# A two-layer graph network on one core: SyncE gathers 16 of the 392 node tiles row by row, and ScalarE issues the fill of the sums' table

## The chip, the cores and the metric

The kernel runs on one core of a Trainium2 chip. The metric is the device time of one launch in microseconds (us); the times shown are of three runs, and one more execution was profiled.

## The reference: what is computed

There are N = 100,000 nodes with D = 48 features each, and E = 25,000 edges, sorted by destination. Each edge has a source node, a destination node, 32 attributes and a weight.

```
h   = relu(layernorm(x))                                  # no learned scale or shift
x   = x + relu(segment_sum(weight * (h @ w)[src], dst) + b)
h   = relu(layernorm(x))
msg = relu(concat(h[dst], h[src], edge_attr) @ W1 + b1) @ W2 + b2
x   = x + segment_sum(msg, dst)
```

So layer one gathers rows of x by source, multiplies by w and sums by destination; layer two gathers rows of the new x by source and by destination, runs a small two-layer network on each edge (128 inputs, 128 hidden, 48 outputs), and sums by destination again. All is float32.

## The kernel before

The edges are padded to 25,088 and cut into NG = 49 groups of GT = 4 tiles of P = 128 edges, so NT = 196 tiles. A tile is one edge per partition.

The work has three stages.

In the **first stage** (phase 0 in the code) GpSimd (POOL in the profile) issues one indirect DMA for each tile that gathers x[src] into `cat[:, i, to_src]`. For each group VectorE (DVE) centres the rows (`centre`, line 275 and 276: a sum, then x minus its mean into `xc`), ScalarE (ACT) squares them (line 370), DVE sums the squares (line 281), ACT takes the root (line 374), and DVE makes the weighted rows `wh` (line 288). TensorE (PE) has spread the group's 512 destinations over all partitions (`spread`, line 440), DVE compares them with each tile's own destinations (line 293) and finds which edge is the first of its destination (line 304), PE sums the rows of equal destination by a product with that 0/1 matrix (line 446), ACT copies the sums out (line 379), PE multiplies them by w, and ACT copies the totals out (line 383, `tot_all`). POOL then adds the group's four tiles of totals to the table `agg` in memory with four indirect DMAs that add (line 202). Edges that aren't the first of their destination are sent to spare rows. The table `agg` has first to be filled with the bias b: 28 DMAs of 672 KB and one for the spare rows (lines 146 and 147), and one for the spare rows of `out` (line 148). SyncE (SP) issues them.

In the **middle stage** (phase 1) POOL gathers agg[src], while SP loads x and agg in 28 pieces, ACT and DVE make the new x, and SP stores it to `x1` and to `out`.

In the **last stage** (phase 2) POOL gathers x1[dst] into `cat[:, i, to_dst]`, DVE and ACT normalise, PE runs the edge network, and the sums by destination are added to `out` like those of the first stage. Here a group's totals are made while the next group is worked on.

What sets the order around the change:

- Each engine works through its own list in order. POOL's list (`interleaved`) gathers AHEAD1 = 14 groups in the first stage (AHEAD3 = 8 in the last), and then alternates: about three gathers of later groups, then the four adds of one group. The adds of group g wait for its totals and for the landing of all adds of the groups before.
- The gathers count up on IN_FLIGHT = 8 semaphores in turn. Before the first gather of group s, POOL waits until DVE has centred group s - 8 (`wait(pool, centred, seq - IN_FLIGHT + 1)`).
- DVE takes the groups in order, and `wait_gathered` stands ahead of each.
- ACT's list begins with `square(0)` and `root(0)`; then, for each group, sums, totals, and square and root of the next.
- SP's list: five small loads, the fill, four small loads, then one load of edge attributes (64 KB) for each of the 49 groups, each behind `centred`; in the middle stage the loads and stores of the pieces; then nothing until the end.

Of the kernel before, what the change touches and what calls it, by code (L numbers as in the profile page):

```python
# [4 lines left out]
N, D, E = 100000, 48, 25000  # L5
DE, HID = 32, 128
P = 128
GT = 4
GE = GT * P
NG = -(-E // GE)  # L10
NT = NG * GT
CHUNK = 28
ROWS = -(-N // (P * CHUNK)) * CHUNK
NPAD = ROWS * P
SPARE = GE
TABLE = NPAD + SPARE
NC = ROWS // CHUNK
EPS = 1e-5

IN_FLIGHT = 8  # L20
DENSE_SLOTS = 5
DENSE_AHEAD = 3
AHEAD1, AHEAD3 = 14, 8
PIECE = CHUNK * D // 3


def gnn_kernel(nc, x, ids, dst_rows, ew, ea, w, b, w1, b1, w2, b2, out):
    f32, i32, bf16 = mybir.dt.float32, mybir.dt.int32, mybir.dt.bfloat16
# [11 lines left out]
    with ExitStack() as ctx:  # L40
        def sb(name, shape, dt=f32):
            return ctx.enter_context(nc.sbuf_tensor(name, shape, dt))

        def sem(name):
            return ctx.enter_context(nc.semaphore(name))

        def sems(name, n):
            return [sem(f"{name}{i}") for i in range(n)]
# [20 lines left out]
        dst_col = sb("dst_col", [P, NT])  # L69
        offset = sb("offset", [P, NT])  # L70
        row_all = sb("row_all", [P, NT], i32)
        lines_i = sb("lines_i", [NG, GE], i32)
        lines = sb("lines", [NG, GE])

# [31 lines left out]
        bias_loaded, ids_loaded, lines_loaded = sem("bias_loaded"), sem("ids_loaded"), sem("lines_loaded")  # L106
        weights_loaded, consts_loaded, ea_loaded = sem("weights_loaded"), sem("consts_loaded"), sem("ea_loaded")
        bias_filled, filled, out_spare_filled = sem("bias_filled"), sem("filled"), sem("out_spare_filled")
        step = sem("step")
        consts_ready = sem("consts_ready")  # L110
        gathered = sems("gathered", IN_FLIGHT)
# [10 lines left out]
        def wait(eng, s, value):  # L122
            if value > 0:
                eng.wait_ge(s, value)

        def tiles_of(g):
            return slice(g * GT, (g + 1) * GT)

        def wait_dense_stored(eng, stored):
            for s in range(DENSE_SLOTS):  # L130
                eng.wait_ge(stored[s], 16 * len(range(s, NC, DENSE_SLOTS)))

        dense_at = [1 + c * (NG - 3) // NC for c in range(NC)]

        block = ctx.enter_context(nc.Block())

        @block.sync
        def _(sp):
            sp.dma_start(b_sb[:, :], b.partition_broadcast(P)).then_inc(bias_loaded, 16)
            sp.dma_start(ids_all[:, :, :, :].rearrange("p g k t -> p (g k t)"), ids).then_inc(ids_loaded, 16)  # L140
            sp.dma_start(lines_i[:, :], dst_rows.rearrange("(g n) -> g n", n=GE)).then_inc(lines_loaded, 16)
            sp.dma_start(weight_all[:, :], ew).then_inc(weights_loaded, 16)
            sp.dma_start(w_sb[:, :], w).then_inc(weights_loaded, 16)
            sp.wait_ge(bias_filled, 1)
            for c in range(NC):
                sp.dma_start(agg_v[:, bass.ts(c, CHUNK * D)], bias_rows[:, :]).then_inc(filled, 16)
            sp.dma_start(agg_spare, bias_rows[:, 0:SPARE // P * D]).then_inc(filled, 16)
            sp.dma_start(out_spare, bias_rows[:, 0:SPARE // P * D]).then_inc(out_spare_filled, 16)
            sp.dma_start(b2_sb[:, :], b2.partition_broadcast(P)).then_inc(consts_loaded, 16)
            sp.dma_start(w1_sb[:, :], w1).then_inc(consts_loaded, 16)  # L150
            sp.dma_start(w2_sb[:, :], w2).then_inc(consts_loaded, 16)
            sp.dma_start(b1_sb[:, :], b1.rearrange("(h a) -> h a", a=1)).then_inc(consts_loaded, 16)
            for g in range(NG):
                wait(sp, centred, g)
                sp.dma_start(cat[:, tiles_of(g), 2 * D:], ea[:, tiles_of(g), :]).then_inc(ea_loaded, 16)

            def load(c):
                s = c % DENSE_SLOTS
                for k, rows in ((0, x_v), (1, agg_v)):
                    sp.dma_start(dense[:, s, k, :], rows[:, bass.ts(c, CHUNK * D)]).then_inc(dense_loaded[s], 16)  # L160

            sp.wait_ge(added1, 16 * NT)
            for c in range(DENSE_AHEAD):
                load(c)
            for c in range(NC):
                s = c % DENSE_SLOTS
                sp.wait_ge(dense_done, c + 1)
                sp.dma_start(x1_v[:, bass.ts(c, CHUNK * D)], dense[:, s, 0, :]).then_inc(x1_stored[s], 16)
                sp.dma_start(out_v[:, bass.ts(c, CHUNK * D)], dense[:, s, 0, :]).then_inc(out_stored[s], 16)
                nxt = c + DENSE_AHEAD  # L170
                if nxt < NC:
                    wait(sp, x1_stored[nxt % DENSE_SLOTS], 16 * (nxt // DENSE_SLOTS))
                    wait(sp, out_stored[nxt % DENSE_SLOTS], 16 * (nxt // DENSE_SLOTS))
                    load(nxt)
            sp.wait_ge(out_spare_filled, 16)
            wait_dense_stored(sp, out_stored)
            sp.wait_ge(added2, 16 * NT)

        @block.gpsimd
        def _(pool):  # L180
            def gather(phase, i, source, to, k):
                g, t = divmod(i, GT)
                seq = phase * NG + g
                if t == 0:
                    wait(pool, centred, seq - IN_FLIGHT + 1)
                pool.indirect_dma_start(to, None, source, bass.IndirectOffsetOnAxis(ap=ids_all[:, g, k, t:t + 1], axis=0))\  # L186
                    .then_inc(gathered[seq % IN_FLIGHT], 16)

            def gather_x(i):
                gather(0, i, x, cat[:, i, to_src], 0)  # L190

            def gather_agg(i):
                gather(1, i, agg, agg_src[:, i // GT % IN_FLIGHT, i % GT, :], 0)

            def gather_x1(i):
                gather(2, i, x1, cat[:, i, to_dst], 1)

            def add(to, g, added, base):
                pool.wait_ge(tot_ready, base + g + 1)
                wait(pool, added, 16 * GT * g)  # L200
                for i in range(g * GT, (g + 1) * GT):
                    pool.indirect_dma_start(to, bass.IndirectOffsetOnAxis(ap=row_all[:, i:i + 1], axis=0),  # L202
                                            tot_all[:, i, :], None, compute_op=ALU.add).then_inc(added, 16)

            def interleaved(gather_tile, ahead, to, added, base, first_add):
                done = ahead * GT
                for i in range(done):
                    gather_tile(i)
                first_add()
                for g in range(NG):  # L210
                    upto = min(NT, ahead * GT + (NT - ahead * GT) * (g + 1) // (NG - 2))
                    for i in range(done, upto):
                        gather_tile(i)
                    done = upto
                    add(to, g, added, base)

            pool.wait_ge(ids_loaded, 16)

            def agg_filled():
                pool.wait_ge(filled, 16 * (NC + 1))  # L220
                pool.wait_ge(row_ready, 1)

            interleaved(gather_x, AHEAD1, agg, added1, 0, agg_filled)
            pool.wait_ge(added1, 16 * NT)
            for i in range(NT):
                gather_agg(i)
            wait_dense_stored(pool, x1_stored)

            def out_begun():
                pool.wait_ge(out_spare_filled, 16)  # L230
                wait_dense_stored(pool, out_stored)

            interleaved(gather_x1, AHEAD3, out, added2, NG, out_begun)

        @block.vector
        def _(dve):
# [20 lines left out]
            passed(nc.vector.transpose(counted[:, :], count[:, 0:32]))  # L257
            passed(nc.vector.tensor_tensor(place[:, :], counted[:, 0:1], quarter[:, :], ALU.add))
            nc.vector.tensor_scalar(ident[:, :], count[:, 0:P], place[:, :], None, ALU.is_equal).then_inc(consts_ready, 1)
            dve.wait_ge(lines_loaded, 16)  # L260
            nc.vector.tensor_copy(lines[:, :], lines_i[:, :]).then_inc(consts_ready, 1)
            for t in range(GT):
                passed(nc.vector.tensor_scalar(spare[:, t:t + 1], place[:, :], float(NPAD + t * P), None, ALU.add),
                       nc.vector.tensor_scalar(earlier[t][:, :], count[:, 0:(t + 1) * P], float(-t * P), place[:, :], ALU.add, ALU.is_lt))
            dve.wait_ge(ids_loaded, 16)
            passed(nc.vector.tensor_copy(dst_col[:, :].rearrange("p (g t) -> p g t", t=GT), ids_all[:, :, 1, :]))
            passed(nc.vector.tensor_tensor(offset[:, :].rearrange("p (g t) -> p g t", t=GT), dst_col[:, :].rearrange("p (g t) -> p g t", t=GT),
                                           spare[:, :].unsqueeze(1).broadcast_to([P, NG, GT]), ALU.subtract))
            dve.wait_ge(weights_loaded, 32)

            def wait_gathered(seq):
                dve.wait_ge(gathered[seq % IN_FLIGHT], 16 * GT * (seq // IN_FLIGHT + 1))

            def centre(seq, rows):
                passed(nc.vector.tensor_reduce(total[:, :], rows, AX.X, ALU.add))  # L275
# [48 lines left out]
            for g in range(NG + 1):  # L324
                seq = NG + g
# [37 lines left out]

        @block.scalar
        def _(act):
            act.wait_ge(consts_ready, 1)

            def square(seq):
# [60 lines left out]

        @block.tensor  # L430
        def _(pe):
            pe.wait_ge(consts_ready, 3)

            def tile(t, width=P):
# [105 lines left out]
```

## Time and profile before

| | |
|---|---|
| three runs | 1514.45, 1516.58, 1517.34 us (median 1516.58) |
| profiled execution | 1516.1 us, its span 1514.0 us |
| mean granted TensorE clock | 0.723 of full speed |
| busy | POOL 78%, PE 55%, DVE 45%, ACT 18% of the span |
| first stage | 0 to 628 us |
| middle stage | 628 to 872 us |
| last stage | 872 to 1514 us |

How to read it: each row of a timeline is one instruction (or several merged, with their count) with its start and its duration. SPq is SyncE's issuing of DMAs, which is not counted as busy. In brackets stands how long the engine was idle before, and what released it; "issue" means that it waited for nothing that the profile shows.

### The profile page before, as it was taken

Reading aid. Unit: us, or ns where it says so; the run is one execution under the profiler, and the core shown is the slowest. Engines: PE = TensorE matmul, PEld = TensorE weight load, DVE = VectorE, ACT = ScalarE, POOL = GpSimd, SP = SyncE. Lnnn points to the kernel's source line nnn. Section 1 sums busy time; section 2 is a strip of 40 time slices with the busy share of each in tenths; the row PEclk is TensorE's granted clock in tenths of the full one; section 3 lists DMA queues with packets and bytes.
Section 4 is the critical chain, followed back from the end, with each engine's and each line's share of the span. In section 5 each row is a group of like instructions: output and inputs, shape, how many; then the busy total and the mean of one; then the engine's idle time right before and its main releaser. Section 6 shows DMA issues by size and latency. Waiting matters only on the chain.

```text
span 1514.0 us, 9050 instructions
## 1 busy us (share of the span) xinstructions
PE 831.1 (55%) x2254; PEld 311.1 (21%) x2254; DVE 674.7 (45%) x1870; ACT 272.8 (18%) x674; POOL 1183.2 (78%) x984
## 2 busy tenths in 40 slices
PE   4777764655454654100000058988868687675783
PEld 1222221211111211000000023333323233232231
DVE  6677744354434354155555544444323233233321
ACT  1111111101001101022223212222212122121210
POOL 6788888888888888677777777888888888888774
PEclk9999877767666767555555558888777677777777
DMA  9722222222222222489999811222222222222221
GB/s 352 227 24 23 23 20 21 19 21 21 18 20 21 18 21 18 123 321 363 347 345 354 315 21 17 16 16 16 16 16 16 16 15 16 16 16 16 15 14 9
DMA packets 122764, 125.04 MB, mean 83 GB/s; under 512 B 94695, under 2 KB 104743, under 8 KB 122712
## 3 DMA queue, kind: packets, MB, share of 16 engines
q0 software_dynamic: 75264, 24.15, 19.1%
q1 hardware_dynamic: 47448, 100.31, 18.3%
q8 instruction: 19, 0.31, 0.1%
q14 instruction: 33, 0.27, 0.1%
HBM read 56.75 MB, written 67.63 MB: 82 GB/s over the span
## 4 chain that ended last, share of the span: by engine, by line
POOL 52%; DMA 16%; issue 15%; PE 10%; DVE 3%; ACT 2%; POOLq 0%; SPq 0%; DVEq 0%
POOL agg L202 16%; POOL cat L186 12%; POOL out_rows L202 12%; POOL agg_src L186 11%; DMA agg<-work,row_all 8%; PE bank L446 6%; DMA out_rows<-work,row_all 6%; PE bank L440 1%; DVE work L293 1%; PE bank L495 1%; PE bank L487 1%; DMA cat<-x,ids_all 1%; DMA agg_src<-agg,ids_all 1%; ACT hidT L424 1%; DVE var L281 0%
## 5 line engine op out<-in xcount | busy, mean ns | idle before, releaser
L446 PE MATMUL bank<-work,wh 128*48 128x512 f32 x392 | 258.3, 822 | 255.3 <-DVE wh L288 255.3
L202 POOL DMA_INDIRECT out_rows<-work,row_all x196 | 307.5, 1569 | 74.2 <-issue 57.3
L202 POOL DMA_INDIRECT agg<-work,row_all x196 | 307.2, 1568 | 63.8 <-issue 59.2
L293 DVE TENSOR_SCALAR work<-bank,dst_col 128x512 f32<-128x512 f32 x392 | 266.6, 743 | 77.7 <-PE bank L446 77.7
L275 DVE TENSOR_REDUCE total<-cat 128x4 f32<-128x192 f32 x98 | 34.3, 350 | 503.1 <-DMA cat<-x,ids_all 273.5
L440 PE MATMUL bank<-lines,ident 49*128 49x512 f32 x196 | 113.9, 664 | 257.0 <-DVE work L321 248.8
L446 PE MATMUL bank<-work,msg 128*48 128x512 f32 x392 | 252.0, 802 | 0.4 <-DVE msg L347 0.4
L186 POOL DMA_INDIRECT cat<-in_x,ids_all x196 | 191.7, 978 | 63.8 <-issue 48.2
L186 POOL DMA_INDIRECT cat<-x,ids_all x196 | 190.5, 972 | 59.7 <-issue 46.9
L186 POOL DMA_INDIRECT agg_src<-agg,ids_all x196 | 186.0, 949 | 61.2 <-issue 59.1
L379 ACT ACTIVATE sumT<-bank 48x512 f32<-48x512 f32 x98 | 57.9, 591 | 523.9 <-PE bank L446 523.9
L446 PEld LDWEIGHTS bank<-work,wh 128*48 128x48 f32 x392 | 60.2, 166 | 416.3 <-DVE wh L288 251.0
L487 PE MATMUL bank<-ident,cat 128*128 128x128 f32 x196 | 50.2, 405 | 129.7 <-DVE cat L288 129.7
L370 ACT ACTIVATE sq<-xc 128x192 f32<-128x192 f32 x147 | 53.0, 360 | 282.7 <-DVE xc L276 282.7
L440 PEld LDWEIGHTS bank<-lines,ident 49*128 49x128 f32 x196 | 30.1, 190 | 337.1 <-DVE work L321 249.0
L304 DVE SCALAR_TENSOR_TENSOR scratch<-bank,dst_col,earlier 128x128 bf16<-128x128 f32 x196 | 95.8, 545 | 0.0
L446 PEld LDWEIGHTS bank<-work,msg 128*48 128x48 f32 x392 | 59.2, 165 | 164.2 <-issue 163.7
L374 ACT ACTIVATE std<-var,eps 128x4 f32<-128x4 f32 x147 | 43.1, 293 | 178.3 <-DVE var L281 178.3
L281 DVE TENSOR_REDUCE var<-sq 128x4 f32<-128x192 f32 x147 | 51.0, 347 | 53.3 <-ACT sq L370 53.3
L321 DVE TENSOR_TENSOR work<-work,bank 128x448 f32<-128x448 f32 x84 | 47.1, 616 | 42.8 <-ACT bank L399 42.8
L501 PE MATMUL bank<-w_sb,hidT 128*128 128x48 f32 x392 | 54.3, 282 | 19.9 <-ACT hidT L424 19.9
L487 PEld LDWEIGHTS bank<-ident,cat 128*128 128x128 f32 x196 | 32.0, 200 | 137.0 <-DVE cat L288 137.0
(42 smaller groups left out, 625.6 us busy)
## 6 DMA issues: line engine op xcount, KB each, us to landing
agg<-bias_rows SPq DMA_DIRECT2D x28, 672.0 KB, 12.9
work<-in_x SPq DMA_DIRECT2D x28, 672.0 KB, 7.4
work<-agg SPq DMA_DIRECT2D x28, 672.0 KB, 9.0
x<-work SPq DMA_DIRECT2D x28, 672.0 KB, 4.0
out_rows<-work SPq DMA_DIRECT2D x28, 672.0 KB, 5.5
cat<-in_x,ids_all POOLq DMA_INDIRECT x196, 2.5
cat<-in_ea SPq DMA_DIRECT2D x49, 64.0 KB, 2.1
agg<-work,row_all POOLq DMA_INDIRECT x196, 3.1
```

The lines of the kernel that those rows point to most:

```text
L186: pool.indirect_dma_start(to, None, source, bass.IndirectOffsetOnAxis(ap=ids_all[:, g, k, t:t + 1], axis=0))\
L202: pool.indirect_dma_start(to, bass.IndirectOffsetOnAxis(ap=row_all[:, i:i + 1], axis=0), tot_all[:, i, :], None, compute_op=ALU.add).then_ ...
L281: nc.vector.tensor_reduce(var[:, seq % 4, :], sq[:, seq % 4, :, :], AX.X, ALU.add).then_inc(var_ready, 1)
L293: last = nc.vector.tensor_scalar(same[:, g % 2, t, :], ps_dst[g % 2][:, :], dst_col[:, g * GT + t:g * GT + t + 1], None, ALU.is_equal)
L304: last = nc.vector.scalar_tensor_tensor(out=scratch[t][:, :], in0=ps_dst[g % 2][:, 0:(t + 1) * P], scalar=dst_col[:, g * GT + t:g * GT + t ...
L321: last = nc.vector.tensor_tensor(piece, piece, ps_dense[c % 2][k][:, 0:PIECE], ALU.add)
L370: nc.scalar.activation(sq[:, seq % 4, :, :], xc[:, seq % 4, :, :], ACT.Square).then_inc(squared, 1)
L379: nc.scalar.activation(sumT[:, n % 2, :], bank[0:D, :], ACT.Copy).then_inc(sumT_ready, 1)
L440: nc.tensor.matmul(ps_dst[g % 2][:, :], ident[0:NG, g:g + 1].broadcast_to([NG, P]), lines[:, :], start=True, stop=True)\
L446: last = nc.tensor.matmul(bank[0:D, :], left[:, g % 2, t, :], same[:, g % 2, t, :], start=t == 0, stop=t == GT - 1)
L487: last = nc.tensor.transpose(ps_catT[:, tile(t)], cat[:, g * GT + t, :], ident[:, :])
L501: last = nc.tensor.matmul(ps_msg[:, tile(t, D)], hidT[:, g % 2, tile(t)], w2_sb[:, :], start=True, stop=True)
```

## The change

SyncE gathers one tile (the fourth) of the groups 3, 9, 15, ..., 45, in the first and in the last stage: 8 groups, 16 tiles. POOL leaves these 16 tiles out of its list; its number of gathers ahead stays 56 and 32, and the rest is spread over the groups as before.

For its tiles SP needs each row's address in a register. DVE copies the 16 columns of node ids into `sp_cols`, PE transposes them, and DVE multiplies them by 48 into `sp_at`, one line of 128 addresses for each tile. SP then loads 8 addresses into registers with one instruction and issues 8 DMAs of one row (192 bytes) each; 16 times for one tile. In the first stage every second set of 8 rows is followed by one load of edge attributes, which no longer waits for `centred`. DVE waits for POOL's tiles and for SP's tile of a group before it centres it.

The fill of `agg` (28 DMAs), and those of both tables' spare rows, are issued from ACT, ahead of its first square. SP's four small loads come right behind its first five.

```
+SP_FIRST, SP_EVERY, SP_TILE, LOADS = 3, 6, GT - 1, 8
+SP_GROUPS = list(range(SP_FIRST, NG, SP_EVERY))
 # SyncE
-            sp.wait_ge(bias_filled, 1)
-            for c in range(NC):
-                sp.dma_start(agg_v[:, bass.ts(c, CHUNK * D)], bias_rows[:, :]).then_inc(filled, 16)
-            sp.dma_start(agg_spare, ...); sp.dma_start(out_spare, ...)
...
-                wait(sp, centred, g)
+            def gather_tile(phase, g, source, columns, between):
+                q, i = sp_slot(phase, g), g * GT + SP_TILE
+                for p in range(0, P, LOADS):
+                    _, starts = nc.values_load_multi_w_load_instructions(
+                        sp_at[q:q + 1, p:p + LOADS], engines=[mybir.EngineType.SP], ...)
+                    for k, start in enumerate(starts):
+                        sp.dma_start(cat[p + k:p + k + 1, i, columns], source[bass.ds(start, D)].rearrange("(a d) -> a d", a=1))\
+                            .then_inc(sp_gathered[q], 16)
+                    between(p // LOADS)
+            sp.wait_ge(sp_at_ready, 1)
+            for g in SP_GROUPS:
+                gather_tile(0, g, x.rearrange("n d -> (n d)"), to_src, lambda n: load_ea(n % 2))
+            load_ea(NG)
...
+            wait_dense_stored(sp, x1_stored)
+            for g in SP_GROUPS:
+                gather_tile(2, g, x1.rearrange("n d -> (n d)"), to_dst, lambda n: None)
 # GpSimd
+                mine = [g * GT + t for g in range(NG) for t in range(pool_tiles(phase, g))]
+                first = done = ahead * GT
+                    upto = min(len(mine), first + (len(mine) - first) * (g + 1) // (NG - 2))
 # VectorE
+            dve.wait_ge(ids_loaded, 16)
+            nc.vector.tensor_copy(sp_cols[:, :, :], ids_all[:, SP_FIRST::SP_EVERY, :, SP_TILE]).then_inc(sp_cols_ready, 1)
+            dve.wait_ge(sp_rows_turned, 1)
+            nc.vector.tensor_scalar(sp_at[:, :], ps_hid[0:2 * NSP, 0:P], float(D), None, ALU.mult).then_inc(sp_at_ready, 1)
...
+                if on_sp(*divmod(seq, NG)):
+                    dve.wait_ge(sp_gathered[sp_slot(*divmod(seq, NG))], 16 * P)
 # ScalarE, ahead of everything else
+            act.wait_ge(bias_filled, 1)
+            for c in range(NC):
+                act.dma_start(agg_v[:, bass.ts(c, CHUNK * D)], bias_rows[:, :]).then_inc(filled, 16)
+            act.dma_start(agg_spare, bias_rows[:, 0:SPARE // P * D]).then_inc(filled, 16)
+            act.dma_start(out_spare, bias_rows[:, 0:SPARE // P * D]).then_inc(out_spare_filled, 16)
 # TensorE
+            nc.tensor.transpose(ps_hid[0:2 * NSP, 0:P], sp_cols[:, :, :].rearrange("p g k -> p (g k)"), ident[:, :]).then_inc(sp_rows_turned, 1)
```

## Rows read from the trace of the kernel before

**Rows 1.** The page, engines: busy us (share of the span) and instructions.
```profile
PE 831.1 (55%) x2254; PEld 311.1 (21%) x2254; DVE 674.7 (45%) x1870; ACT 272.8 (18%) x674; POOL 1183.2 (78%) x984
```
**Rows 2.** Groups of POOL's instructions: count, busy us, mean ns, idle before and releasers.
```profile
L202 POOL DMA_INDIRECT out_rows<-work,row_all x196 | 307.5, 1569 | 74.2 <-issue 57.3 <-ACT work L383 14.6 <-DMA out_rows<-work,row_all 2.3
...
L186 POOL DMA_INDIRECT cat<-in_x,ids_all x196 | 191.7, 978 | 63.8 <-issue 48.2 <-DMA agg<-work,row_all 10.7 <-DMA ids_all<-in_ids 4.4
```
**Rows 3.** The chain that ended last, from 299.90: start us, us, what.
```profile
299.90 3.14 DMA agg<-work,row_all
```
**Rows 4.** POOL's timeline: the next add after that one (three gathers between).
```profile
305.60 1.61 POOL L202 DMA_INDIRECT agg<-work,row_all  x1 [0.30 <-issue]
```
**Rows 5.** SyncE's timeline at the start: issues of DMAs.
```profile
0.76 0.38 SPq L139 DMA_DIRECT2D b_sb<-in_b  x1
...
2.46 0.43 SPq L143 DMA_DIRECT2D w_sb<-in_w  x1
4.75 35.69 SPq L146 DMA_DIRECT2D agg<-bias_rows  x28
...
43.71 1.60 SPq L149 DMA_DIRECT2D b_sb<-in_b  x1
```
**Rows 6.** ACT's first instructions, from its timeline.
```profile
16.24 1.28 ACT L370 ACT_TABLE_LOAD   x1 [16.24 <-DVE xc L276]
...
20.98 0.30 ACT L374 ACTIVATE std<-var,eps 128x4 f32<-128x4 f32 x1 [1.77 <-DVE var L281]
```
**Rows 7.** DVE's timeline: groups 0, 1, 3 and 6 centred.
```profile
15.41 0.35 DVE L275 TENSOR_REDUCE total<-cat 128x4 f32<-128x192 f32 x1 [4.73 <-DMA cat<-in_x,ids_all]
...
22.37 0.36 DVE L276 SCALAR_TENSOR_TENSOR xc<-total,cat 128x192 f32<-128x192 f32 x1
...
43.08 0.36 DVE L276 SCALAR_TENSOR_TENSOR xc<-total,cat 128x192 f32<-128x192 f32 x1
...
67.92 0.36 DVE L276 SCALAR_TENSOR_TENSOR xc<-total,cat 128x192 f32<-128x192 f32 x1
```
**Rows 8.** POOL's timeline: its first add of the first stage.
```profile
78.26 1.61 POOL L202 DMA_INDIRECT agg<-work,row_all  x1 [0.30 <-issue]
```
**Rows 9.** The line of the edge attributes' loads: issue ns min/median/max, first and last start.
```profile
L155 SPq DMA_DIRECT2D cat<-in_ea x49: 367/368/3544, 50.1 to 590.3; - x49
DMA to landing us min/median/max: 2.0/2.1/9.0
```
**Rows 10.** SyncE's timeline: back-to-back issues and the middle stage's last.
```profile
628.55 0.34 SPq L160 DMA_DIRECT2D work<-in_x  x1
628.93 0.43 SPq L160 DMA_DIRECT2D work<-agg  x1
629.40 0.43 SPq L160 DMA_DIRECT2D work<-in_x  x1
...
866.21 0.32 SPq L168 DMA_DIRECT2D x<-work  x1
```
**Rows 11.** Last stage: group 3 centred (DVE), its totals (ACT), its first add (POOL).
```profile
904.74 0.36 DVE L276 SCALAR_TENSOR_TENSOR xc<-total,cat 128x192 f32<-128x192 f32 x1
...
933.84 0.32 ACT L383 ACTIVATE work<-bank 128x192 f32<-128x192 f32 x1
...
953.62 1.61 POOL L202 DMA_INDIRECT out_rows<-work,row_all  x1 [0.31 <-issue]
```
**Rows 12.** Group 45 of the first stage: centred (DVE), totals (ACT), first add (POOL).
```profile
557.15 0.36 DVE L276 SCALAR_TENSOR_TENSOR xc<-total,cat 128x192 f32<-128x192 f32 x1
...
570.70 0.33 ACT L383 ACTIVATE work<-bank 128x192 f32<-128x192 f32 x1 [1.29 <-PE bank L461]
...
589.62 1.61 POOL L202 DMA_INDIRECT agg<-work,row_all  x1 [0.30 <-issue]
```
**Rows 13.** Group 45 of the last stage: its first add (POOL).
```profile
1462.48 1.61 POOL L202 DMA_INDIRECT out_rows<-work,row_all  x1 [2.89 <-ACT work L383]
```
**Rows 14.** The page, DMA issues: count, KB each, us from issue to landing.
```profile
x<-work SPq DMA_DIRECT2D x28, 672.0 KB, 4.0
```

More of the change, by code:

```diff
@@ L1 @@
+import itertools
 import concourse.bass as bass
@@ L24 @@
 PIECE = CHUNK * D // 3
+SP_FIRST, SP_EVERY, SP_TILE, LOADS = 3, 6, GT - 1, 8
+SP_GROUPS = list(range(SP_FIRST, NG, SP_EVERY))
+NSP = len(SP_GROUPS)
 def gnn_kernel(nc, x, ids, dst_rows, ew, ea, w, b, w1, b1, w2, b2, out):
@@ L71, in gnn_kernel @@
         row_all = sb("row_all", [P, NT], i32)
+        sp_cols = sb("sp_cols", [P, NSP, 2])
+        sp_at = sb("sp_at", [2 * NSP, P], i32)
         lines_i = sb("lines_i", [NG, GE], i32)
@@ L108, in gnn_kernel @@
         bias_filled, filled, out_spare_filled = sem("bias_filled"), sem("filled"), sem("out_spare_filled")
+        sp_cols_ready, sp_rows_turned, sp_at_ready = sem("sp_cols_ready"), sem("sp_rows_turned"), sem("sp_at_ready")
+        sp_gathered = sems("sp_gathered", 2 * NSP)
         step = sem("step")
@@ L131, in wait_dense_stored, with on_sp, pool_tiles, sp_slot @@
                 eng.wait_ge(stored[s], 16 * len(range(s, NC, DENSE_SLOTS)))
+        def on_sp(phase, g):
+            return phase != 1 and g in SP_GROUPS
+        def pool_tiles(phase, g):
+            return GT - on_sp(phase, g)
+        def sp_slot(phase, g):
+            return SP_GROUPS.index(g) * 2 + phase // 2
+        def gathered_until(seq):
+            return 16 * sum(pool_tiles(*divmod(q, NG)) for q in range(seq % IN_FLIGHT, seq + 1, IN_FLIGHT))
         dense_at = [1 + c * (NG - 3) // NC for c in range(NC)]
@@ L143, in _ @@
             sp.dma_start(w_sb[:, :], w).then_inc(weights_loaded, 16)
-            sp.wait_ge(bias_filled, 1)
-            for c in range(NC):
-                sp.dma_start(agg_v[:, bass.ts(c, CHUNK * D)], bias_rows[:, :]).then_inc(filled, 16)
-            sp.dma_start(agg_spare, bias_rows[:, 0:SPARE // P * D]).then_inc(filled, 16)
-            sp.dma_start(out_spare, bias_rows[:, 0:SPARE // P * D]).then_inc(out_spare_filled, 16)
             sp.dma_start(b2_sb[:, :], b2.partition_broadcast(P)).then_inc(consts_loaded, 16)
@@ L152, in _, with load_ea @@
             sp.dma_start(b1_sb[:, :], b1.rearrange("(h a) -> h a", a=1)).then_inc(consts_loaded, 16)
-            for g in range(NG):
-                wait(sp, centred, g)
-                sp.dma_start(cat[:, tiles_of(g), 2 * D:], ea[:, tiles_of(g), :]).then_inc(ea_loaded, 16)
+            def gather_tile(phase, g, source, columns, between):
+                q, i = sp_slot(phase, g), g * GT + SP_TILE
+                for p in range(0, P, LOADS):
+                    _, starts = nc.values_load_multi_w_load_instructions(
+                        sp_at[q:q + 1, p:p + LOADS], engines=[mybir.EngineType.SP],
+                        skip_runtime_bounds_check_because="a node's id times D, and every table has a row for it")
+                    for k, start in enumerate(starts):
+                        sp.dma_start(cat[p + k:p + k + 1, i, columns], source[bass.ds(start, D)].rearrange("(a d) -> a d", a=1))\
+                            .then_inc(sp_gathered[q], 16)
+                    between(p // LOADS)
+            loads_of_ea = iter(range(NG))
+            def load_ea(count):
+                for g in itertools.islice(loads_of_ea, count):
+                    sp.dma_start(cat[:, tiles_of(g), 2 * D:], ea[:, tiles_of(g), :]).then_inc(ea_loaded, 16)
+            sp.wait_ge(sp_at_ready, 1)
+            for g in SP_GROUPS:
+                gather_tile(0, g, x.rearrange("n d -> (n d)"), to_src, lambda n: load_ea(n % 2))
+            load_ea(NG)
             def load(c):
@@ L203, in add, with interleaved @@
                                             tot_all[:, i, :], None, compute_op=ALU.add).then_inc(added, 16)
-            def interleaved(gather_tile, ahead, to, added, base, first_add):
-                done = ahead * GT
-                for i in range(done):
+            def interleaved(phase, gather_tile, ahead, to, added, base, first_add):
+                mine = [g * GT + t for g in range(NG) for t in range(pool_tiles(phase, g))]
+                first = done = ahead * GT
+                for i in mine[:first]:
                     gather_tile(i)
@@ L210, in interleaved @@
                 for g in range(NG):
-                    upto = min(NT, ahead * GT + (NT - ahead * GT) * (g + 1) // (NG - 2))
-                    for i in range(done, upto):
+                    upto = min(len(mine), first + (len(mine) - first) * (g + 1) // (NG - 2))
+                    for i in mine[done:upto]:
                         gather_tile(i)
@@ L221, in agg_filled @@
                 pool.wait_ge(row_ready, 1)
-            interleaved(gather_x, AHEAD1, agg, added1, 0, agg_filled)
+            interleaved(0, gather_x, AHEAD1, agg, added1, 0, agg_filled)
             pool.wait_ge(added1, 16 * NT)
@@ L231, in out_begun @@
                 wait_dense_stored(pool, out_stored)
-            interleaved(gather_x1, AHEAD3, out, added2, NG, out_begun)
+            interleaved(2, gather_x1, AHEAD3, out, added2, NG, out_begun)
         @block.vector
@@ L264, in _ @@
                        nc.vector.tensor_scalar(earlier[t][:, :], count[:, 0:(t + 1) * P], float(-t * P), place[:, :], ALU.add, ALU.is_lt))
-            dve.wait_ge(ids_loaded, 16)
             passed(nc.vector.tensor_copy(dst_col[:, :].rearrange("p (g t) -> p g t", t=GT), ids_all[:, :, 1, :]))
@@ L271, in wait_gathered @@
             def wait_gathered(seq):
-                dve.wait_ge(gathered[seq % IN_FLIGHT], 16 * GT * (seq // IN_FLIGHT + 1))
+                dve.wait_ge(gathered[seq % IN_FLIGHT], gathered_until(seq))
+                if on_sp(*divmod(seq, NG)):
+                    dve.wait_ge(sp_gathered[sp_slot(*divmod(seq, NG))], 16 * P)
             def centre(seq, rows):
@@ L431, in _ @@
         def _(pe):
+            pe.wait_ge(consts_ready, 2)
+            pe.wait_ge(sp_cols_ready, 1)
+            nc.tensor.transpose(ps_hid[0:2 * NSP, 0:P], sp_cols[:, :, :].rearrange("p g k -> p (g k)"), ident[:, :]).then_inc(sp_rows_turned, 1)
             pe.wait_ge(consts_ready, 3)
```

## The prediction

> **What bounds the kernel now.** I read the busy times first: POOL is busy 78% of the span, PE 55%, DVE 45% [rows 1]. Then POOL's groups: its idle time is almost all "issue", the 0.3 us between two of its own instructions, and of real waits there are only 14.6 us for totals in the last stage, 2.3 + 4.6 for landings at the ends of the stages, and 4.4 for the first ids [rows 2]. So POOL's list of indirect DMAs is the length of the first and the last stage. A gather costs it (191.7 + 63.8 - 4.4)/196 = 1.28 us with its gap (I take the last stage's as the same), an add 1.57 + 0.30 = 1.87 us. The adds of a group must wait until those of the group before have landed, 3.14 us after the last was issued, at 303.04 [rows 3]; the next add starts at 305.60 [rows 4], so the gathers between leave 2.5 us to spare. A group with one gather less (1.28) still hides the landing. Gathers taken from POOL are thus worth their full price, as long as nothing else comes late.
>
> **What is saved.** 16 gathers of 1.28 us: 8 in each stage, 10.2 us each, 20.4 us in all. POOL makes as many gathers ahead of its first add as before (58 in the first stage, 32 and some in the last), so all of the saving comes after the first adds.
>
> **What the fill costs on ACT.** On SP the 28 fills took 35.7 us to issue (1.27 each), and with the two spare pieces SP was free at 43.7; the five loads before them took some 0.42 each [rows 5]. The fill seems to be issued at the pace at which its 28 x 672 KB = 18.9 MB drain, so I take the same 39 us on ACT. ACT's first square starts at 16.24 now, with two table loads, and its first root at 20.98 [rows 6]. After the change it starts at 43.7: table load 1.28, square 0.36, table load 1.28 put the root at 46.7, 25.8 us later than now. All that hangs on it moves by 25.8: group 1 centred at 22.7 becomes 48.5, group 3 at 43.4 becomes 69.2, group 6 at 68.3 becomes 94.1 [rows 7]; DVE and ACT can't catch up, since the square of group g+1 stands behind the totals of group g (9.1 us a group from group 1 to 6).
> POOL feels this by its wait for `centred`: its 58 gathers ahead of the first add now reach all four tiles of group 14 (two tiles are SP's), and group 14 waits for group 6. So add 0 comes at 94.1 + 0.3 + 4 x 1.25 = 99.4 instead of 78.26 [rows 8]: **21.1 us lost**. A queue that costs nothing on SP is ahead of everything on ACT.
>
> **What SP needs for a tile, T.** The trace has no one-row DMA and no load of a register. Issues of plain DMAs: 0.32 to 0.43 us, from start to start 0.38 and 0.47 [rows 10]; 0.37 for 64 KB in short rows [rows 9]; the size hardly matters. I take 0.41 for a row with its registers, 52.5 us for 128. One load of 8 registers I take as another such slot, 0.35, 5.6 us for 16: **T = 58**. From below: rows at 0.30 and free loads, 38. From above: rows at 0.47, and a load like the shortest trip to memory and back, 2.0 us [rows 9]: 60 + 32 = 92.
> The Trainium skill, "DMA: Bandwidth & Descriptors", section "Latency and other measured facts", puts the floor of a register load at about 600 ns; by that figure T would be an estimated 62 and the time about 12 us above my sum. No row here shows such a load.
>
> **First stage.** SP can begin when the addresses are there, which I put at 9.3: DVE is done with its constants at 10.7, the identity comes midway in them, and a copy, a transposition and a product follow; DVE is idle for 4.7 us before 15.41, which hides these [rows 7]. If it's 2 us later, all below is 2 later. Its first tile is due at 9.3 + T + 8 edge loads of 0.41 + 3 for landing = 73.6; group 3 is centred at 74.4 instead of 69.2, 5.2 more. Add 0 is then at 104.6, +26.3 against now. The second tile: 9.3 + 2 x 61.3 + 3 = 134.9, group 9 centred at 135.7; POOL asks for it before its gather of group 17, 31.4 after add 0, 136.0: just hidden. Later tiles are due every 6 groups, 68 us, and SP needs 61: hidden. With the saving: +26.3 - 10.2 = **+16.1**.
>
> **Last stage.** SP starts when its last store to x1 has landed: 866.2 + 4.0 [rows 10, 14], with the semaphore 870.5. First tile 870.5 + 58 + 2.1 (landing [rows 9]) = 930.6; group 3 is centred at 931.3 instead of 905.1. Its totals come 29.1 later (933.84 + 0.32 - 905.1), since they are made in the next group's turn: 960.4, where POOL wants them at 953.6 [rows 11]: 6.8 lost. Later tiles are due every 72 us and come every 58. +6.8 - 10.2 = **-3.4**.
>
> The middle stage is untouched. The adds and gathers share the DMA engines with 2048 rows more beside 75,000, which I cost at nothing; the lead of gathers over adds covers it, 14 groups in the first stage and 8 in the last; should each of the 98 groups wait 0.1 more for a landing, 10 us. **Sum**: 16.1 - 3.4 = +12.7 on the profiled execution's 1516.1 (span 1514.0 and 2.1 around it): **1529**. The profiled one lies 0.5 below the median of 1516.58.
>
> **Rivals.**
> (a) *SP also waits for the fill.* A 24 KB load behind the fill took 1.60 us to issue on SP [rows 5], not 0.4. If SP's rows have to pass ACT's fills one by one (1.27 + 0.41), only 20 are out by 43.7; the other 108 take 49, and the first tile lands near 96. Group 3 then costs 27.5 instead of 5.2: 1529 + 22 = **1552**. Against it: what was full may be SP's own queue, which is empty now. The Trainium skill, "Perfetto Trace Analysis", section "DMA Instruction — HWDGE (DVE, Sync)", speaks for it: the block that generates descriptors is shared by the sequencers that issue such DMAs, and locked for one at a time. And "DMA: Bandwidth & Descriptors", "Issuing engines are not separate DMA queues", says that another issuer saves only the time of issuing.
> (b) *SP becomes the bound.* SP must do 8 tiles in each stage. From T of about 71 the last tile decides: with T = 80 the first stage's comes at 9.3 + 20 + 640 + 3 = 672, totals 14.3 later [rows 12], add 45 at 687 instead of 589.6, +97. Last stage: 870.5 + 640 + 3 + 29 = 1543 against 1462.5 [rows 13], +80. Together **1693**, and 16 us more for each us of T. For it: the unknown price of registers, twice 1024 times. Against: every issue in the trace is near 0.4.
> (c) *Cheap rows, same time.* With T of 50 or less neither first tile is late (group 3 waits for ACT anyway, and 870.5 + 50 + 32 is 952.5): 21.1 - 20.4 = +0.7, **1517**. The five groups of the start could go at the 8.3 us of groups 3 to 6 (4 less, 1513) or the 10.4 of groups 1 to 3 (6 more).
> (d) *Faster.* If ACT's 30 issues took 0.43 each as SP's first five, ACT is free at 17.6 and the 25.8 vanish. Then the first tile alone decides: T = 45 gives group 3 at 61.4, add 0 at 91.5, +13.3 - 20.4; T of 35 or less keeps nearly the whole 20: 1498 to 1509, say **1503**. Against it: the fill's issues took 1.27 each on SP, where a lone issue of the same size takes 0.32 [rows 5, 10]; that is the transfer holding them back, whoever issues.
> That the change doesn't do what it says would show as 196 POOL gathers in a stage; the lists speak against it.
>
> **How the numbers follow.** My forecast (T from 51 to 68, 1519 to 1559) 35%; (a) 20%; (b) 17%; (c) 20%; (d) 8%. Three runs of one kernel can tell about 0.2%, 3 us. Faster by more: (d) and a third of (c) and a bit, 17%. Within: 11%. Slower: 72%. The range from 1503 to 1610 leaves out half of (d) and most of (b). The likeliest case's own range is 1519 to 1559.
>
> **What would show it.** Fill issues on ACT up to 44 and the first square after it; POOL idle some 25 us between 50 and 100, released by DVE's `xc`; 188 gathers in each outer stage; SP's rows at 0.36 to 0.47 from start to start and a gap of 0.35 at every eighth; the first tile of the last stage landing at 931 and POOL waiting some 7 us for ACT's totals before add 3. A first square before 30, rows above 0.55 or below 0.3, or DVE waiting for SP's tiles after group 9, would make it wrong.

## The result, and the profile after

| | us |
|---|---|
| kernel before | 1516.96 (median of four) |
| changed kernel | **1574.19** (1573.77 to 1574.75) |
| ratio | 1.038, 95% interval 1.0364 to 1.0396 |
| predicted | 1529, range 1503 to 1610, slower at 72% |

The kernel became slower, as forecast, and the time lies in the range. But the loss is 57 us and not 13, more than four times the size: the first of SyncE's tiles, which was to cost 5 us beyond ScalarE's part, came far later.

One of the four executions of experiment 4 below took 1695.02 us where the others took 1502.7 to 1504.2; it counts as a slow one and is left out there.

The page of the changed kernel, engines (busy us, share of the span, instructions), against [rows 1]:

```profile
PE 842.2 (54%) x2255; PEld 312.3 (20%) x2255; DVE 675.3 (43%) x1872; ACT 273.0 (17%) x674; POOL 1169.0 (74%) x968
```

POOL is busy 14.2 us less (16 instructions fewer), and its share falls from 78% to 74%: the work was taken away as planned, and waits took its place. Its waits in the changed kernel (us in total, times, longest), against the idle times in [rows 2]:

```profile
POOL cat L225 <- DVE xc L321: 69.9, 7, 44.4
...
POOL out_rows L241 <- ACT work L433: 26.6, 8, 11.4
```

Before, the first of these was nearly nothing in the first stage, and the second 14.6. One wait of 44.4 us is most of the change. POOL's timeline in the first stage shows it, and the first add, which stood at 78.26 in [rows 8]:

```profile
59.66 0.94 POOL L225 DMA_INDIRECT cat<-in_x,ids_all  x1 [6.60 <-DVE xc L321]
...
108.73 0.94 POOL L225 DMA_INDIRECT cat<-in_x,ids_all  x1 [44.38 <-DVE xc L321]
115.30 0.94 POOL L225 DMA_INDIRECT cat<-in_x,ids_all  x1 [1.89 <-DVE xc L321]
125.15 0.94 POOL L225 DMA_INDIRECT cat<-in_x,ids_all  x1 [5.18 <-DVE xc L321]
134.55 0.94 POOL L225 DMA_INDIRECT cat<-in_x,ids_all  x1 [4.71 <-DVE xc L321]
...
139.55 1.61 POOL L241 DMA_INDIRECT agg<-work,row_all  x1 [0.30 <-issue]
```

The chain that [rows 7] show (groups 3 and 6 centred at 43.4 and 68.3) now stands behind SyncE's tile. DVE's timeline at group 3:

```profile
107.72 0.35 DVE L320 TENSOR_REDUCE total<-cat 128x4 f32<-128x192 f32 x1 [38.62 <-DMA cat<-in_x]
```

DVE is idle for 38.62 us until rows of SyncE land. (`cat<-in_x` without `ids_all` is SyncE's own gather; the one with it is POOL's.) SyncE's and ACT's issues in the same stretch, the first to be held against [rows 5], the second against [rows 6]:

```profile
10.93 18.74 SPq L178 DMA_DIRECT2D cat<-in_x  x16
29.72 1.10 SPq L186 DMA_DIRECT2D cat<-in_ea  x1
32.96 18.62 SPq L178 DMA_DIRECT2D cat<-in_x  x16
51.63 1.09 SPq L186 DMA_DIRECT2D cat<-in_ea  x1
54.90 8.67 SPq L178 DMA_DIRECT2D cat<-in_x  x16
...
64.97 7.44 SPq L178 DMA_DIRECT2D cat<-in_x  x16
72.47 0.41 SPq L186 DMA_DIRECT2D cat<-in_ea  x1
73.81 7.03 SPq L178 DMA_DIRECT2D cat<-in_x  x16
...
4.84 35.70 ACTq L413 DMA_DIRECT2D agg<-bias_rows  x28
...
44.14 1.28 ACT L420 ACT_TABLE_LOAD   x1 [44.14 <-issue]
```

Sixteen rows take 18.7 us at first and 7.0 to 7.6 later. ACT's part went as forecast, within half a us: 28 fills in 35.70 us, the first table load at 44.1 where 43.7 was expected.

The two profiled spans (1514.0 and 1572.9) differ by 58.9 us, and the trace shows where they arose. Add 0 of the first stage came 61.3 later, POOL waited 6.8 for group 9, and 8 gathers less gave back 10.2, which makes 57.9. Group 48's adds are indeed at 678.13 instead of 619.90, 58.2 later. The first gather of the last stage is at 933.04 instead of 874.53, 58.5 later: the middle stage changed next to nothing. The last stage cost 0.4.

### The profile page after: what moved, and what is told of

Its sections match the earlier page's. It is cut to its first block, busy times and chain, and to the rows that moved or that the text cites. A ratio compares the mean times of both kernels' runs of the same rounds, so it can differ in the third digit from the quotient of the medians.

```text
span 1572.9 us, 15458 instructions
## 1 busy us (share of the span) xinstructions
PE 842.2 (54%) x2255; PEld 312.3 (20%) x2255; DVE 675.3 (43%) x1872; ACT 273.0 (17%) x674; POOL 1169.0 (74%) x968
## 4 chain that ended last, share of the span: by engine, by line
POOL 41%; SPq 19%; issue 17%; DMA 12%; PE 6%; DVE 3%; ACT 1%; POOLq 0%; DVEq 0%
SPq L178 13%; POOL out_rows L241 13%; POOL agg_src L225 10%; POOL agg L241 10%; POOL cat L225 8%; DMA out_rows<-work,row_all 5%; DMA agg<-work,row_all 4%; SPq L174 4%; PE bank L499 4%; DMA agg_src<-agg,ids_all 1%; DVE work L338 1%; SPq L186 1%; PE bank L493 1%; DMA cat<-x,ids_all 1%; PE bank L548 1%
## 5 line engine op out<-in xcount | busy, mean ns | idle before, releaser
L499 PE MATMUL bank<-work,wh 128*48 128x512 f32 x392 | 270.8, 856 | 299.7 <-DVE wh L333 299.7
L241 POOL DMA_INDIRECT out_rows<-work,row_all x196 | 307.7, 1570 | 85.8 <-issue 57.0
L241 POOL DMA_INDIRECT agg<-work,row_all x196 | 308.2, 1572 | 63.6 <-issue 58.9
L225 POOL DMA_INDIRECT cat<-in_x,ids_all x188 | 183.8, 978 | 129.2 <-DVE xc L321 69.5
L225 POOL DMA_INDIRECT agg_src<-agg,ids_all x196 | 186.3, 950 | 61.3 <-issue 58.8
L225 POOL DMA_INDIRECT cat<-x,ids_all x188 | 182.8, 972 | 57.4 <-issue 47.0
L429 ACT ACTIVATE sumT<-bank 48x512 f32<-48x512 f32 x98 | 57.9, 591 | 536.2 <-PE bank L499 536.2
```

Source lines behind the costliest of these rows:

```text
L429: nc.scalar.activation(sumT[:, n % 2, :], bank[0:D, :], ACT.Copy).then_inc(sumT_ready, 1)
L499: last = nc.tensor.matmul(bank[0:D, :], left[:, g % 2, t, :], same[:, g % 2, t, :], start=t == 0, stop=t == GT - 1)
```

## The experiments

All are held against the kernel before, run on the same chip at the same time.

**1. The fill alone.** Is ACT's part real, and does anything give it back?

```
 # the kernel before
-  SyncE issues the 28 + 2 fills
+  ScalarE issues them, ahead of its first square
```

> The kernel before, with only the fill's 30 issues moved from SyncE to ScalarE; POOL gathers every tile. Theory (the fill holds ScalarE's first square and with it the chain of centring): group 6 is centred near 94, add 0 comes at 94.1 + 0.3 + 2 x 1.25 = 97 instead of 78, 18.6 us lost and never given back: 1535. Rival (only late rows of SyncE cost anything in the changed kernel, ScalarE's part is hidden in the 14 groups gathered ahead): 1517.

1536.96 us, ratio 1.0133 (1.0111 to 1.0155): 20.6 us lost, 2 more than expected. The theory holds and the rival falls. The last gathers ahead of the first add wait for DVE:

```profile
97.76 0.94 POOL L181 DMA_INDIRECT cat<-in_x,ids_all  x1 [5.26 <-DVE xc L271]
99.01 0.94 POOL L181 DMA_INDIRECT cat<-in_x,ids_all  x1 [0.30 <-issue]
```

Add 0 follows at 100.25, 22 later than before.

**2. The fill back on SyncE, rows behind it.** Is it ACT's late start that decides in the changed kernel?

```
 # the changed kernel
-  ScalarE issues the fills
+  SyncE issues them, ahead of its rows
```

> The changed kernel, with the fill issued from SyncE again, ahead of the rows; ScalarE is free from the start. Theory (in the changed kernel the first tile's landing at about 107 decides, ScalarE's part is covered by it): SyncE begins its rows near 50, the tile lands near 127, group 3 is centred 20 us later than in the changed kernel, add 0 comes near 159: 1574 + 20 = 1594. Rival (ScalarE's late start is what costs): the 21 us come back, 1553.

1590.9 us, ratio 1.0486 (1.0469 to 1.0504). Freeing ACT made it 17 us slower still, since the first tile is later:

```profile
52.19 11.13 SPq L183 DMA_DIRECT2D cat<-in_x  x16
...
125.17 0.94 POOL L230 DMA_INDIRECT cat<-in_x,ids_all  x1 [67.01 <-DVE xc L326]
```

So in the changed kernel the tile of group 3 decides, and ACT's 21 us lie beneath it: taking them away gives nothing back.

**3. The fill behind the first tile.** Why were the first rows slow?

```
 # the changed kernel, ScalarE
             act.wait_ge(bias_filled, 1)
+            act.wait_ge(sp_gathered[0], 16 * P)
```

> The changed kernel, with the fill held back on ScalarE until SyncE's first tile has landed, so that no transfer of the fill is under way while those 128 rows are issued. To be read for the rows, not for its time, which gets longer. Theory (the rows are slow while the fill's bytes drain on the DMA engines): every row from the first at 0.40 us, a load of 8 registers some 0.9, the tile lands at 10.9 + 65.3 + 3.3 + 2 = 81.5 instead of 107. Rival (SyncE's first rows are slow for a reason of their own, such as the first use of the code or of the table in memory): rows of 1.0 to 1.2 us from 11 to 50 as before.

1601.66 us (one run; it is read for its rows, not for its time). SyncE's timeline:

```profile
9.65 7.12 SPq L178 DMA_DIRECT2D cat<-in_x  x16
16.82 0.42 SPq L186 DMA_DIRECT2D cat<-in_ea  x1
18.15 7.57 SPq L178 DMA_DIRECT2D cat<-in_x  x16
...
70.21 7.03 SPq L178 DMA_DIRECT2D cat<-in_x  x16
77.29 0.41 SPq L186 DMA_DIRECT2D cat<-in_ea  x1
78.62 16.95 SPq L178 DMA_DIRECT2D cat<-in_x  x16
```

The very first rows go at full pace, the tile is out at 77.3, and as soon as ACT begins the fill (78.27) sixteen rows take 17 us. It's the fill that slows them, not a first use. In which way, the changed kernel shows, row by row:

```profile
42.43 1.62 ACTq L415 DMA_DIRECT2D out_rows<-bias_rows  x1
43.48 0.28 SPq L178 DMA_DIRECT2D cat<-in_x  x1
43.93 0.96 SPq L178 DMA_DIRECT2D cat<-in_x  x1
...
48.23 0.99 SPq L178 DMA_DIRECT2D cat<-in_x  x1
...
56.36 0.93 SPq L178 DMA_DIRECT2D cat<-in_x  x1
57.46 0.54 SPq L178 DMA_DIRECT2D cat<-in_x  x1
58.17 0.23 SPq L178 DMA_DIRECT2D cat<-in_x  x1
```

ACT's last issue ends at 44.05, but rows stay at 0.84 to 1.02 until 57 and are at 0.23 from 58. (The first row behind each load of registers takes 0.28 at either time: it follows a pause of 2 us, and it is the rows right behind another row that are slow.) So passing ACT's issues one by one can't be what slows them after 44.05, and their pace before it is the same. The DMA engines are still draining the fill. In the stretches below the last two numbers of a line are the busy share of the 16 DMA engines and the GB/s that they moved:

```profile
40.00:44.00 4.00, 0.00 (x0) 0.00 (x0) 0.00 (x0) 0.00 (x0) 3.09 (x4) 1.00 1.03 401
54.00:56.00 2.00, 2.00 (x9) 0.86 (x7) 0.00 (x0) 0.59 (x1) 0.00 (x0) 1.00 1.00 359
57.00:58.00 1.00, 0.00 (x0) 0.00 (x0) 0.61 (x4) 0.52 (x2) 0.00 (x0) 0.67 0.50 184
58.00:60.00 2.00, 1.21 (x2) 0.44 (x3) 1.90 (x7) 0.00 (x0) 0.34 (x1) 0.50 0.23 60
```

They are full until 56, and the rows are fast again as soon as they are not. This fits the Trainium skill, "DMA: Bandwidth & Descriptors", section "Issuing engines are not separate DMA queues": DMAs of all issuers run on the same 16 engines and interleave there, and a second issuer saves only the time of issuing. Whether a row waits for room in the queue of its DMA engine or in the block that writes descriptors, no run here tells apart.

**4. Later groups.** Is SyncE's help worth its full price where nobody waits for it?

```
 # the changed kernel, fill on SyncE as in the kernel before
-  SyncE's tiles: groups 3, 9, ..., 45 in both outer stages
+  first stage 10, 16, ..., 46 (7); last stage 6, 12, ..., 48 (8)
```

> Fill on SyncE as in the kernel before; SyncE's tiles are those of the groups 10, 16, ..., 46 in the first stage (7) and 6, 12, ..., 48 in the last (8), late enough that no engine should want them before they land. Theory (POOL's list is the length, and the changed kernel lost by late first tiles alone): 15 gathers of 1.28 us saved and nothing lost, 1517 - 19 = 1498. Rival (2000 small DMAs slow POOL's own gathers and adds, or the tail of the last stage is bound by the totals' latency and gives nothing): 1510 to 1520.

1503.4 us, ratio 0.9914 (0.9894 to 0.9934): 13.0 us **faster** than the kernel before, though 5 above the 1498 expected. The first stage gave 8.5 (adds of group 48 at 611.42), near the 9.0 of its 7 gathers. In the last stage POOL was 17.2 ahead at group 40's add (1380.65 against 1397.88), 8.7 of it won in that stage by 7 gathers, and had lost 5.4 of it at the end (group 48 at 1487.24 against 1499.07). Its waits:

```profile
POOL out_rows L247 <- ACT work L438: 21.1, 7, 10.7
```

The kernel before has 14.6 there [rows 2]. The 6.5 us more of this wait, less the one gather saved on the way, are what was lost there. The 1920 small DMAs of SyncE did not slow POOL's own gathers and adds. What this last wait hangs on, these rows show (POOL, DVE, ACT and POOL again):

```profile
1452.22 1.02 POOL L231 DMA_INDIRECT cat<-x,ids_all  x1 [0.30 <-issue]
...
1454.58 0.35 DVE L330 TENSOR_REDUCE total<-cat 128x4 f32<-128x192 f32 x1 [19.25 <-DMA cat<-x,ids_all]
...
1467.08 0.32 ACT L438 ACTIVATE work<-bank 128x192 f32<-128x192 f32 x1
...
1467.68 1.61 POOL L247 DMA_INDIRECT out_rows<-work,row_all  x1 [10.67 <-ACT work L438]
```

The first is the gather of group 47's last tile, which POOL issues behind the adds of group 45. Group 46's totals are made in group 47's turn, and so group 46's adds wait for this gather.

**5. Last gathers sooner.** Does this loop give the gain back in the tail?

```
 # the kernel of experiment 4; the kernel before alike
-    upto = ... (g + 1) // (NG - 2)
+    upto = ... (g + 1) // (NG - 5)      # last stage only
```

> The kernel with SyncE's later groups (1503.8), with POOL's gathers of the last stage spread over 44 groups instead of 47, so that they end three groups sooner. That kernel was 17 us ahead of the kernel before at add 40 of the last stage and only 12 at its end, with POOL waiting 21 us for ScalarE's totals in the last groups. Theory (the loop from a late gather to its group's totals and POOL's add binds the tail, and gives back a part of what is saved): these waits fall to 7 to 10 us, three groups without gathers each wait 2.3 for the landing of the adds before, 1503.8 - 12 + 7 = 1499. Rival (TensorE's pace, not the lead of the gathers, sets the tail): the waits stay and the landings come on top, 1510.

> The kernel before, with only the last stage's gathers spread over 44 groups instead of 47; no SyncE gathers. Theory (the tail's loop costs the kernel before too, 14.6 us of waits for totals): 1516.5 - 6 + 7 = 1517, about the same, since there's less to win than with SyncE's tiles. Rival (the tail is bound by TensorE): 1523.

The kernel of experiment 4 with this: 1492.06 us, ratio 0.9838 (0.9822 to 0.9854). The kernel before with this: 1510.7, ratio 0.9961 (0.9946 to 0.9975). They won some 11.3 and 5.5 us by it, both more than expected, since the waits for totals went nearly altogether. POOL's waits of the first of the two:

```profile
POOL out_rows L247 <- DMA out_rows<-work,row_all: 11.6, 5, 2.4
...
POOL out_rows L247 <- ACT work L438: 1.2, 4, 0.3
```

So the tail was bound by that loop and not by TensorE's pace: a late gather, the totals that wait for it, and POOL's adds behind these. The faster POOL's list is, the more this loop shows. And with the loop gone from both, SyncE's tiles are worth 1510.7 - 1492.06 = 18.6 us, near the full price of 15 gathers (19.2).

**6. Loads of 32.** What is the price of a register load?

```
-SP_FIRST, SP_EVERY, SP_TILE, LOADS = 3, 6, GT - 1, 8
+SP_FIRST, SP_EVERY, SP_TILE, LOADS = 3, 6, GT - 1, 32
```

> The changed kernel, with 32 addresses loaded by one instruction of SyncE instead of 8, so 4 loads for a tile instead of 16. In the changed kernel a tile takes 65.3 us in the last stage: 128 rows of 0.40 and 16 gaps of 0.9 at the loads. Theory (a load has a fixed price): T = 51.2 + 4 x 0.9 = 55, the last stage's first tile is 10 us earlier. Rival (it costs by the register, 0.11 each): T stays at 65.

1559.78 us (one run). The eight tiles of the last stage, first of the changed kernel and then of this one:

```profile
929.59 522.51 SPq L178 DMA_DIRECT2D cat<-x  x1024
```

```profile
71.40 0.42 SPq L186 DMA_DIRECT2D cat<-in_ea  x1
74.08 26.06 SPq L178 DMA_DIRECT2D cat<-in_x  x60
...
921.72 480.99 SPq L178 DMA_DIRECT2D cat<-x  x1024
```

A tile takes 65.3 us with 8 at a time and 60.1 with 32. From an edge load's end to the next row it is 0.93 us for 8 registers (72.88 to 73.81 above) and 2.26 for 32 (71.82 to 74.08): a fixed 0.49 and 0.055 for each register. Neither theory is right: the price has both parts. The loads themselves stand in the two traces too, first of the changed kernel and then of this one (shortest, median and longest in ns):

```profile
L174 SPq TENSOR_LOAD <-sp_at x256: 699/789/2187, 8.8 to 1448.1; - x128
```

```profile
L174 SPq TENSOR_LOAD <-sp_at x64: 2050/2137/7105, 8.8 to 1387.5; - x64
```

The Trainium skill, "DMA: Bandwidth & Descriptors", section "Latency and other measured facts", puts the floor of such a load at about 600 ns. The trace agrees: the shortest load of 8 registers took 699.

**7. Without the tile of group 3.** Does this tile carry the loss? The edit takes it out of both outer stages.

```
-SP_FIRST, SP_EVERY, SP_TILE, LOADS = 3, 6, GT - 1, 8
+SP_FIRST, SP_EVERY, SP_TILE, LOADS = 9, 6, GT - 1, 8
```

> The changed kernel, fill on ScalarE, without SyncE's tile of group 3 in both outer stages: its tiles are those of the groups 9, 15, ..., 45, 14 in all. Theory (of the 58 us lost, what the moved fill alone doesn't cost is the lateness of the first and second tile, counted from SyncE's start): the first tile, of group 9, lands near 107, before group 9's turn at 121; nothing but ScalarE's 18.6 to 21 us stays, against 14 x 1.28 = 18 saved: 1516.5 + 1 to 3 = 1518 to 1520. Rival (rows of SyncE cost by their number, by contention with POOL's DMAs): 14/16 of the loss stays, about 1567.

1521.38 us, ratio 1.0028 (1.0015 to 1.0040). Taking 14 tiles instead of 16 gives back 53 of the 57 us. POOL's waits:

```profile
POOL cat L225 <- DVE xc L321: 25.8, 7, 5.7
POOL out_rows L241 <- ACT work L433: 15.8, 5, 7.4
```

The first is ACT's part, as in experiment 1, and 44.1 less than in the changed kernel; the second is near the 14.6 of the kernel before, and 10.8 less. So the first stage's tile of group 3 carried some 44 us and the last stage's some 11, against 2.6 saved by the two. What stays is ACT's 21 against 18 saved.

**8. Nine tiles in the last stage.** Is there more?

```
 # the kernel of experiment 5
-  LOADS 8; last stage 6, 12, ..., 48; (NG - 5)
+  LOADS 32; last stage 6, 11, ..., 46; (NG - 4)
```

> The 1492 kernel (SyncE's later groups, last gathers sooner), with one load for 32 addresses (a tile in 60 us instead of 65), SyncE's tiles of the last stage at the groups 6, 11, ..., 46 (9 instead of 8), and the last stage's gathers spread over 45 groups instead of 44. Theory (POOL's list and the landings after the last gathers are the length): one gather of 1.28 and one landing of 2.3 less, 1488.5. Rival (SyncE falls behind at one tile every five groups, 60 us of work in 60 us of time, or the tail's waits for totals come back): 1492 to 1500.

1490.35 us, ratio 0.9824 (0.9807 to 0.9840): 27 us below the kernel before, and 2 above what was expected. Against the 1492.06 of experiment 5 the intervals overlap, so this last step isn't shown to win anything.

## Why the prediction was wrong, point by point

- *POOL's list is the length, a gather is worth 1.28 us.* Right. Experiment 4 gave 8.5 us for the 7 gathers of the first stage, and 8.7 for the 7 of the last stage up to group 40, where 9.0 each was due.
- *The fill on ACT costs 21.1 us.* Right in its way, and a little small. In experiment 1 POOL makes two gathers fewer behind this wait, and the same working gives 18.6 for it; it lost 20.6, and add 0 was at 100.25 where 97 was expected.
- *The first tile is due at 73.6.* **This is the step that failed.** DVE could begin with it only at 107.72 and had group 3 centred at 108.5, 34 us after the 74.4 of the forecast. Three terms of the sum were too small. The greatest had been left at nothing: 35 of the rows fell into the fill's drain. They took from 10.9 to 57.5, 46.6 us, where the same 35 in experiment 3 took 18.6, which is 28 more. Then T is 65.3 and not 58, 7.3 more: a row with its registers costs 0.39 to 0.40 (0.41 was taken), but a load of 8 registers 0.9 instead of 0.35. And SyncE began at 10.9, not 9.3. These are 36.9 us together. The 3 us taken for landing were 2 too much, as DVE began 1.0 after the last row's issue had ended (106.68). POOL waited 69.9 in all for DVE, where ACT's delay alone made it wait 24.1 (experiment 1).
- *Rival (a), SyncE also waits for the fill*, gave 1552. Its place was right; its way and its size were not. It had the rows pass ACT's issues one by one and go free at 43.7, when ACT's issuing ends, with the tile at 96. They stayed slow until 57, and the ten rows from 43.93 to 57.3 took some 8 us longer than the same ten in experiment 3. These 8, and the 7 of T, are most of what it lacked.
- *The signs.* The forecast named rows above 0.55 as one that would make it wrong. It came: in the drain the rows were some 1.1 us apart from start to start (16 in 18.7 us, with a load of registers among them).
- *The second tile is just hidden.* It was not: POOL waited 6.8 us for group 9. The first tile's lateness moved both sides alike, so this is the longer T, 7.3, less the 1.1 that the forecast had to spare.
- *The last stage gives 3.4.* It cost 0.4. DVE began with the tile at 995.51, 65.9 after SyncE's start (929.59), as T says, and the wait was 11.4 and not 6.8. It fell on add 2 rather than add 3, because the totals of group 2 are made in the turn of group 3:

```profile
1010.65 1.61 POOL L241 DMA_INDIRECT out_rows<-work,row_all  x1 [11.43 <-ACT work L433]
```

- *Rival (b), SyncE as the bound*, needed T above 71; at 65.3 later tiles came in time. *(c)* needed T of 50 or less. *(d)* needed ACT's issues at 0.43 each, and they took 1.27.

## What to carry to other kernels

A helper that is slower than the engine it relieves must be given work that is wanted late. Here 16 tiles from group 3 on, with the fill moved to make room for them, cost 57 us; 15 tiles of later groups, with the fill left where it was, are worth 18.6. When the issuing of large transfers is moved to an engine that computes, that engine's first instruction waits for it (44 us here, of a drain of some 57), and small transfers of a third engine can be slowed beyond it: here until the DMA engines were no longer full, not until the last issue had ended. When the bound engine gets faster, look at the tail of its list, where a fixed latency takes over.

## What the runs showed of the hardware that was not expected

- A DMA of one row with its address in a register costs SyncE 0.23 us to issue, 0.39 from start to start with two register instructions (33 and 29 ns); the shortest plain issue of a tile in [rows 10] is 0.32. A single row is cheaper to issue than a tile.
- While the fill (28 DMAs of 672 KB, issued by ACT) drained, the same issue took 0.84 to 1.02 us, except for the first behind a load (0.28), and the gap that a load of 8 registers leaves between two rows was 2.1 to 2.4 us instead of 0.9 to 1.0.
- Registers are loaded at a fixed price and one for each: the load took 0.79 us (median) for 8 and 2.14 for 32.
- 2048 such rows beside POOL's DMAs left POOL's own instructions as they were: the mean of a first-stage gather is 978 ns and of a last-stage add 1570 in the changed kernel, against 978 and 1569 in [rows 2].
